# Retention heads of a decoder pair: keys left out by a Gram matrix per head, and the values of all heads made ahead of the queries

## The chip, the cores and the metric

One core of one Trainium2 chip. The metric is the device time of one execution in microseconds. Times of the trace are microseconds from the start of the span of one profiled execution.

## The reference

Two layers on 2,048 tokens (8 sequences of 256) of width 512: a cross attention, a feed-forward layer with weights rounded to eight bits, a retention layer and a mixture of experts. The change is in the retention, with four heads of 128 columns and a context of as many tokens:

```python
Q = jnp.einsum('bshd,hde->bshe', xh, Wh)
K = jnp.einsum('bshd,hde->bshe', kh, Wh)
V = jnp.einsum('bshd,hde->bshe', vh, Wh)
scores = jnp.einsum('bshe,bthe->bhst', Q, K) / jnp.sqrt(jnp.float32(hd))
masked = scores * Dn[None, :, :, :]
A = jnp.maximum(jnp.abs(masked.sum(axis=0)), 1.0)
O = jnp.einsum('hst,bthe->bshe', A, V).reshape(b, s, dim)
```

The context is both kh and vh, so K and V are equal. Dn is a table of decay factors with zeros over the diagonal; the scores are summed over the sequences, so that there is one A per head for all of them. xh is the normalised residual stream.

## The kernel before

Every engine has one program, and semaphores alone order them. The feed-forward layer runs first, in four groups of 512 tokens; VectorE then adds its last result (`add_down`), and the rows of the last group are normalised in `rows_normalise`, turned by TensorE (`transpose_group`, into banks 0 to 3 of PSUM) and split into f16 high and low parts (`split_hi` on ScalarE, `split_lo` on VectorE). The groups ahead of it have been turned by DMA during the feed-forward layer.

The retention goes head by head over all 2,048 tokens, in four groups of 512, a PSUM bank each (0 to 3). `keys` (line 723) multiplies the turned context `ctxT` by Wh in f32 and gives the keys turned, which ScalarE copies to `kT` (`copy_projections`, line 1037). `values` (line 730) turns them back with the identity matrix, and ScalarE copies them to `v`. `queries_scores` (line 737) makes the queries in f16 parts, three matmuls a group, waits until all four copies to `qT` are done, and makes the scores in f32: eight matmuls of 256 columns into bank 4 and eight of 128 into bank 5. VectorE (line 1374) multiplies the scores by `decay` and writes `weightT`. `outputs` (line 754) multiplies these weights by the values, into banks 6 and 7, and VectorE copies the results over `ctxT` of the same head. Heads 1 to 3 run in a loop on every engine. TensorE's order in it is keys h, outputs h-1, values h, queries and scores h. GpSimd hands over the Wh of the next head in `wh_head` (line 531).

Around it: ScalarE and VectorE split Wh, and later the gate and output weights `wgo_f32`, into high and low parts (lines 1035, 1055, 1364, 1369). SyncE loads Wh and these weights at about 182 us, `decay` and three small tables when the feed-forward layer is done, and then stores rows of padding to `sorted_x`. Behind the retention a stage by tiles starts with `gate_project(0)` and the outputs of the last head.

A semaphore that counts copies starts with the free places of its buffers, so `room(s, n)` stands for a free place and `done(s, n)` for the end of step n.

## Time and profile before

| | |
|---|---|
| median of 3 runs | 952.25 us (952.03 to 954.46) |
| the profiled execution | 954.08 us, span 952.3 us |
| mean granted clock of TensorE | 0.951 |
| TensorE, matmuls | 837.1 us busy (88%) |
| TensorE, weight loads | 438.0 us (46%) |
| VectorE, ScalarE, GpSimd | 488.4, 281.0, 287.8 us |
| HBM | 135 GB/s over the span |

PE is TensorE's matmuls, PEld its weight loads, which run beside them; DVE is VectorE, ACT ScalarE, POOL GpSimd, SP SyncE. A duration of a matmul in the trace reaches from its start to its last result and overlaps with the next ones, so the pace is read from the distance of starts. A granted clock of 1.00 is 2.4 GHz and 0.50 is 1.2 GHz. In a timeline, x16 is the number of records put into one line, and the bracket at its end is the idle time ahead of it with what ended it.

### The profile page before, as it was taken

What the parts mean: (1) busy time and instruction counts of PE and PEld (TensorE: products, weight loads), DVE (VectorE), ACT (ScalarE), POOL (GpSimd) and SP (SyncE); (2) the same over time, 40 slices, a digit from 0 to 9 for tenths busy, and PEclk for the clock granted to TensorE, in tenths of its full rate; (3) what the DMA queues carried; (4) which work ended last, traced back from release to release, by engine and by line L of the source; (5) the groups of instructions that cost most, each with busy time, mean ns of one, the idle gap of its engine ahead of it and who ended that gap; (6) DMA issues with size and microseconds to landing.
All of it is one profiled execution on the core that took longest, in us unless ns stands there. A gap on an engine that the chain in (4) does not pass through costs nothing. (4 is left out here: it accounts for less than half of the span.)

```text
span 952.3 us, 12947 instructions
## 1 busy us (share of the span) xinstructions
PE 837.1 (88%) x4135; PEld 438.0 (46%) x4135; DVE 488.4 (51%) x871; ACT 281.0 (30%) x454; POOL 287.8 (30%) x244
## 2 busy tenths in 40 slices
PE   4788777899999999779997997997994999999993
PEld 3555432344444444355553443443452555555551
DVE  4489688657878695642226888652220211211220
ACT  1221222135545545522312222211110322332331
POOL 1011044300110010000006775146311555555555
PEclk9989998899999999979998999997995999999998
DMA  9911023427979979493014777644899788979984
GB/s 302 348 62 61 10 100 88 126 90 226 247 230 258 263 201 267 160 348 115 0 50 110 190 182 184 205 169 185 208 412 293 121 129 130 135 130 131 134 120 61
DMA packets 189940, 161.50 MB, mean 170 GB/s; under 512 B 141248, under 2 KB 155328, under 8 KB 189888
## 3 DMA queue, kind: packets, MB, share of 16 engines
q1 hardware_dynamic: 172832, 129.05, 50.8%
q0 software_dynamic: 14944, 22.85, 12.0%
q10 hardware_dynamic: 2112, 8.91, 2.4%
q8 instruction: 33, 0.54, 0.2%
q14 instruction: 19, 0.16, 0.0%
HBM read 70.85 MB, written 57.35 MB: 135 GB/s over the span
## 5 line engine op out<-in xcount | busy, mean ns | idle before, releaser
L685 PE MATMUL bank<-xT,wq 128*128 128x512 f16 (+1 forms) x768 | 175.5, 382 | 2.6 <-DVE xT L1256 2.6
L602 POOL DMA_INDIRECT out<-xn,tail x78 | 121.2, 1554 | 119.9 <-ACT xn L1133 51.5
L897 PE MATMUL bank<-experts,xgT 128*128 x468 | 142.2, 317 | 2.2 <-DMA xgT<-sorted_x 2.2
L898 PE MATMUL bank<-experts,xgT 128*128 x468 | 142.1, 317 | 0.0
L685 PEld LDWEIGHTS bank<-xT,wq 128*128 128x128 f16 x768 | 75.7, 99 | 96.4 <-issue 4.7
L1613 DVE SCALAR_TENSOR_TENSOR th<-bank,tg 128x352 f32<-128x352 f32 x39 | 20.5, 525 | 154.3 <-ACT tg L1122 154.3
L915 PE MATMUL bank<-experts,thT 128*128 x351 | 84.1, 386 | 13.6 <-DMA thT<-th_parts 12.6
L698 PE MATMUL bank<-wq,fT_hi 128*128 128x512 f16 x192 | 76.2, 397 | 19.4 <-DVE fT_lo L1317 16.6
L498 POOL TENSOR_SCALAR vareps<-meanvar 128x2 f32<-128x2 f32 (+1 forms) x16 | 6.0, 377 | 288.0 <-DVE meanvar L1240 216.6
L698 PE MATMUL bank<-wq,fT_lo 128*128 128x512 f16 x192 | 76.1, 396 | 0.0
L842 PE MATMUL bank<-xT,sw_split 128*128 128x512 f16 (+1 forms) x288 | 66.0, 391 | 6.7 <-DVE hp L1486 6.7
L1312 DVE SCALAR_TENSOR_TENSOR fused<-bank,scales,silu 128x512 f32<-128x512 f32 x48 | 35.7, 745 | 49.4 <-issue 32.2
L897 PEld LDWEIGHTS bank<-experts,xgT 128*128 128x128 f16 x468 | 46.3, 99 | 30.3 <-issue 3.1
L898 PEld LDWEIGHTS bank<-experts,xgT 128*128 128x128 f16 x468 | 46.3, 99 | 27.3
L915 PEld LDWEIGHTS bank<-experts,thT 128*128 128x128 f16 x351 | 34.7, 99 | 51.7 <-issue 16.7
L1122 ACT ACTIVATE tg<-bank 128x352 f32<-128x352 f32 x39 | 18.1, 464 | 131.0 <-PE bank L898 131.0
L799 PE MATMUL bank<-wgo_hi,zT 128*128 128x512 f16 x128 | 43.5, 403 | 12.0 <-DMA zT<-z_parts 11.9
L1007 ACT ACTIVATE fT_hi<-fused 128x512 f16<-128x512 f32 x48 | 30.0, 626 | 69.8 <-DVE fused L1312 69.8
L1301 DVE SCALAR_TENSOR_TENSOR unit_split<-unit_f,unit_split 128x1088 f16<-128x1088 f32 x36 | 46.2, 1284 | 8.0 <-ACT unit_split L991 7.9
L842 PEld LDWEIGHTS bank<-xT,sw_split 128*128 128x128 f16 (+1 forms) x288 | 31.3, 110 | 39.8 <-DVE hp L1486 7.2
L996 ACT ACTIVATE silu<-bank,scales 128x512 f32<-128x512 f32 x48 | 32.9, 686 | 51.6 <-PE bank L685 51.4
L991 ACT ACTIVATE unit_split<-unit_f 128x1088 f16<-128x1088 f32 x36 | 39.8, 1106 | 21.2 <-DMA unit_f<-in_experts 21.0
(198 smaller groups left out, 1290.7 us busy)
## 6 DMA issues: line engine op xcount, KB each, us to landing
unit_f<-in_experts SPq DMA_DIRECT2D x36, 544.0 KB, 4.8
split_w<-unit_split SPq DMA_DIRECT2D x36, 544.0 KB, 3.8
sorted_x<-pad_row SPq DMA_DIRECT2D x3, 3341.0 KB, 25.5
raw<-in_ffn SPq DMA_DIRECT2D x12, 768.0 KB, 4.5
experts<-split_w ACTq DMA_DIRECT2D x4, 2176.0 KB, 23.2
experts<-split_w SPq DMA_DIRECT2D x16, 272.0 KB, 3.2
experts<-split_w SPq DMA_DIRECT2D x2, 2176.0 KB, 20.0
x_res<-in_x SPq DMA_DIRECT2D x8, 512.0 KB, 10.2
```

The costliest lines, as they stand in the source:

```text
L602: pool.indirect_dma_start(o, bass.IndirectOffsetOnAxis(tail[:, i, 0:1], 0), ty[:, i % YR, half[h]], None, compute_op=ALU.add,).then_inc(t_ ...
L685: last = pe.matmul(bank[at][:], wq[:, c, (t * KC + k) * P:(t * KC + k + 1) * P], part[:, k, bass.ds(g * GW, GW)], start=(k == 0 and part i ...
L698: last = pe.matmul(bank[4 + i][:], part[:, c % FR, i * P:(i + 1) * P], wq[:, c, 2 * DIM:QW], start=(c == 0 and part is fT_hi), stop=(c == ...
L799: last = pe.matmul(bank[4 + t % 2][:], zT[:, t % 2, part * KC + k, :], w[:, 1, k, :], start=(k == 0 and n == 0), stop=(k == KC - 1 and n = ...
L842: last = pe.matmul(bank[at][0:rows, :], w1_part(w, k, t * HID + c * P, rows), part[:, k, m * GW:(m + 1) * GW], start=(k == 0 and i == 0), ...
L897: pe.matmul(bank[2 * half][:, 0:HID], rows, experts[:, home, at:at + HID], start=first, stop=end)
L898: last = pe.matmul(bank[2 * half + 1][:, 0:HID], rows, experts[:, home, at + HID:at + 2 * HID], start=first, stop=end)
L915: last = pe.matmul(bank[4][:], thT[:, half, part * 3 + c, :], block[:, :, w, 2 * HID + c * P:2 * HID + (c + 1) * P], start=(c == 0 and n = ...
L991: act.activation(unit_split[:, slot, 0, :], unit_f32[:, slot, :], ACT.Copy, scale=WS).then_inc(u_hi, 1)
L996: act.activation(silu[:, slot, :], bank[slot][:], ACT.Silu, scale=gscale[:, c:c + 1]).then_inc(b_silu, 1)
L1301: dve.scalar_tensor_tensor(unit_split[:, slot, 1, :], unit_f32[:, slot, :], WS, unit_split[:, slot, 0, :], ALU.mult, ALU.subtract).then_in ...
L1312: dve.scalar_tensor_tensor(fused[:, c % 2, :], bank[2 + slot][:], uscale[:, c:c + 1], silu[:, slot, :], ALU.mult, ALU.mult).then_inc(b_fus ...
```

## The change

With G = Wh times Wh transposed for each head, the scores x Wh (c Wh)^T are x G c^T. The changed kernel makes the four matrices G once (`grams`, from the transposed Wh that a new input `whT` brings), splits them into f16 parts, multiplies the rows by G where it multiplied them by Wh (`queries`), and makes the scores against `ctxT` itself. `keys`, `kT`, `wh_head` and GpSimd's copies are gone. The values are made directly: a tile of 128 tokens of `ctxT` is the stationary operand and Wh the moving one, 16 matmuls of 128 by 128 a head in f32. The values of heads 0, 1 and 2 and the Gram matrices come ahead of the last group's transposes, those of head 3 behind them and in banks 4 to 7; each head has its own buffer `v[h]`. From then on TensorE's order is queries h, outputs h-1, scores h, written out for the heads, and the scores wait for the copies of the queries group by group. The splitting of the gate and output weights moves behind the queries on ScalarE and behind the outputs of heads 0 and 1 on VectorE.

```diff
--- before.py
+++ after.py
@@ -81,7 +81,7 @@
         with ExitStack() as late:
             xn_all = sb(late, "xn_all", [P, TILES, ROW], U32)
         ctxT = sb(top, "ctxT", [P, KC, TOK], F32)
-        sb(top, "two_slots", [P, BLOCK - KC * TOK], F32)
+        whT = sb(top, "end_of_slot_1", [P, BLOCK - KC * TOK], F32)
         with ExitStack() as early:
             ctx_nat = sb(early, "ctx_nat", [P, TILES, DIM], F32)
         xT = sb(top, "xT", [P, 2 * KC, TOK], F16)
@@ -141,11 +141,10 @@
         ret = ExitStack()
         wgo_f32 = sb(ret, "wgo_f32", [P, 2, KC, DIM], F32)
         wh_f32 = sb(ret, "wh_f32", [P, HEADS, P], F32)
-        wh_head = sb(ret, "wh_head", [P, P], F32)
-        wh_hi = sb(ret, "wh_hi", [P, HEADS, P], F16)
-        wh_lo = sb(ret, "wh_lo", [P, HEADS, P], F16)
-        kT = sb(ret, "kT", [P, TOK], F32)
-        v = sb(ret, "v", [P, TILES, P], F32)
+        sb(ret, "gap", [P, P], F32)
+        gram_hi = sb(ret, "gram_hi", [P, HEADS, P], F16)
+        gram_lo = sb(ret, "gram_lo", [P, HEADS, P], F16)
+        v = [sb(ret, f"v{h}", [P, TILES, P], F32) for h in (0, 3)]
         decay = sb(ret, "decay", [P, ROWT, HEADS, SEQ], F32)
         qT = sb(ret, "qT", [P, TOK], F32)
         scaled = sb(ret, "scaled", [P, SEQ + P], F32)
@@ -161,6 +160,10 @@
         gn_vareps = sb(ret, "gn_vareps", [P, TILES], F32)
         gn_rstd = sb(ret, "gn_rstd", [P, TILES], F32)
         y_norm = sb(ret, "y_norm", [P, DIM], F32)
+        with ExitStack() as over_products:
+            sb(over_products, "end_of_down", [P, 88], F32)
+            for h in (1, 2):
+                v.insert(h, sb(over_products, f"v{h}", [P, TILES, P], F32))
         y_gamma = sb(ret, "y_gamma", [P, DIM], F32)
         y = sb(ret, "y", [P, DIM], F32)
         w_relu = sb(ret, "w_relu", [P, DIM], F32)
@@ -392,6 +395,7 @@
                 turn_parts(1, i, i)
             sp.wait_ge(w_quant, done(w_quant, FC - 1))
             sp.dma_start(wh_f32[:], wh_in).then_inc(weights_loaded, 16)
+            sp.dma_start(whT[:], whT_in.rearrange("e h d -> e (h d)")).then_inc(weights_loaded, 16)
             sp.dma_start(wgo_f32[:, 0], wg_in.rearrange("(k p) n -> p k n", p=P)).then_inc(weights_loaded, 16)
             sp.dma_start(wgo_f32[:, 1], wo_in.rearrange("(k p) n -> p k n", p=P)).then_inc(weights_loaded, 16)
 
@@ -521,14 +525,9 @@
                 group_inverse(g + 1, nb)
                 group_inverse(g - 1, nr)
             group_inverse(GROUPS - 2, nr)
-            pool.wait_ge(weights_loaded, 48)
-            pool.tensor_copy(wh_head[:], wh_f32[:, 0, :]).then_inc(c_head, 1)
             group_inverse(GROUPS - 1, nr)
             pool.wait_ge(b_resid, TILES)
             pool.memset(weightT[:], 1.0).then_inc(filled, 1)
-            with pool.Fori(1, HEADS) as h:
-                hold(pool, c_proj, h * 12 - 8)
-                pool.tensor_copy(wh_head[:], wh_f32[:, h, :]).then_inc(c_head, 1)
 
             def group_deviation(t):
                 pool.wait_ge(g_vareps, t + 1)
@@ -720,40 +719,46 @@
             down_chunk(GROUPS - 1, FC - 1)
 
 
-            def keys(h):
-                pe.wait_ge(c_head, h + 1)
+            def values(h, first_bank):
                 for i in range(GROUPS):
-                    pe.wait_ge(c_copied, room(c_copied, h * 12 + i))
-                    pe.matmul(bank[i][:], wh_head[:], ctxT[:, h, i * GW:(i + 1) * GW],
-                              start=True, stop=True).then_inc(c_proj, 1)
-
-            def values(h):
+                    if h < 3:
+                        pe.wait_ge(c_copied, room(c_copied, GROUPS * h + i))
+                    for j in range(GT):
+                        t = GT * i + j
+                        last = pe.matmul(bank[first_bank + i][:, j * P:(j + 1) * P], ctxT[:, h, t * P:(t + 1) * P],
+                                         wh_f32[:, h, :], start=True, stop=True)
+                    last.then_inc(c_proj, 1)
+
+            def grams():
+                pe.wait_ge(b_scaled, done(b_scaled, TILES - GT))
+                for h in range(HEADS):
+                    head = slice(h * P, (h + 1) * P)
+                    last = pe.matmul(bank[4][:, head], whT[:, head], whT[:, head], start=True, stop=True)
+                last.then_inc(c_gram, 1)
+
+            def queries(h):
                 for i in range(GROUPS):
-                    pe.wait_ge(c_copied, done(c_copied, h * 12 + i))
-                    for j in range(GT):
-                        last = pe.transpose(bank[i][:, j * P:(j + 1) * P], kT[:, (GT * i + j) * P:(GT * i + j + 1) * P], ident[:])
-                    last.then_inc(c_proj, 1)
-
-            def queries_scores(h):
-                for i in range(GROUPS):
-                    pe.wait_ge(c_copied, room(c_copied, h * 12 + 8 + i))
-                    for n, (w, part) in enumerate(((wh_hi, xT_hi), (wh_hi, xT_lo), (wh_lo, xT_hi))):
+                    pe.wait_ge(c_copied, room(c_copied, GROUPS * (HEADS + h) + i))
+                    for n, (w, part) in enumerate(((gram_hi, xT_hi), (gram_hi, xT_lo), (gram_lo, xT_hi))):
                         last = pe.matmul(bank[i][:], w[:, h, :], part[:, h, i * GW:(i + 1) * GW],
                                          start=(n == 0), stop=(n == 2))
                     last.then_inc(c_proj, 1)
-                pe.wait_ge(c_copied, done(c_copied, h * 12 + 11))
+
+            def scores(h):
                 pe.wait_ge(c_masked, room(c_masked, h))
                 for b in range(BATCH):
-                    pe.matmul(bank[4][:, 0:SEQ], kT[:, b * SEQ:b * SEQ + P], qT[:, b * SEQ:(b + 1) * SEQ],
+                    if b % 2 == 0:
+                        pe.wait_ge(c_copied, done(c_copied, GROUPS * (HEADS + h) + b // 2))
+                    pe.matmul(bank[4][:, 0:SEQ], ctxT[:, h, b * SEQ:b * SEQ + P], qT[:, b * SEQ:(b + 1) * SEQ],
                               start=(b == 0), stop=(b == BATCH - 1))
                 for b in range(BATCH):
-                    last = pe.matmul(bank[5][:, 0:P], kT[:, b * SEQ + P:(b + 1) * SEQ], qT[:, b * SEQ + P:(b + 1) * SEQ],
+                    last = pe.matmul(bank[5][:, 0:P], ctxT[:, h, b * SEQ + P:(b + 1) * SEQ], qT[:, b * SEQ + P:(b + 1) * SEQ],
                                      start=(b == 0), stop=(b == BATCH - 1))
                 last.then_inc(c_scores, 1)
 
             def outputs(h):
                 pe.wait_ge(c_weights, h + 1)
-                vv = v[:].rearrange("p (b j) e -> p j b e", j=ROWT)
+                vv = v[h][:].rearrange("p (b j) e -> p j b e", j=ROWT)
                 for j in range(ROWT):
                     for half in range(2):
                         o = 2 * j + half
@@ -763,24 +768,26 @@
                                              vv[:, m, 4 * half:4 * half + 4, :], start=(m == 0), stop=(m == ROWT - 1))
                         last.then_inc(c_o_ps, 1)
 
-            keys(0)
-            values(0)
-            pe.wait_ge(c_copied, done(c_copied, 7))
+            pe.wait_ge(weights_loaded, 64)
+            values(0, 0)
+            grams()
+            values(1, 0)
+            values(2, 0)
+            pe.wait_ge(c_copied, done(c_copied, 3 * GROUPS - 1))
             transpose_group(GROUPS - 1, nr)
-            pe.wait_ge(nr["lo"], done(nr["lo"], 1))
             pe.wait_ge(c_lo, 1)
             pe.wait_ge(b_scaled, done(b_scaled, TILES - 1))
-            pe.wait_ge(filled, 2)
+            values(3, 4)
+            pe.wait_ge(nr["lo"], done(nr["lo"], 1))
             for i in range(2):
                 pe.wait_ge(p_turned[i], 16 * GT * (GROUPS - 1))
-            queries_scores(0)
-            with pe.Fori(1, HEADS) as h:
-                keys(h)
+            queries(0)
+            pe.wait_ge(filled, 2)
+            scores(0)
+            for h in range(1, HEADS):
+                queries(h)
                 outputs(h - 1)
-                values(h)
-                queries_scores(h)
-
-
+                scores(h)
 
             def gate_project(t):
                 pe.wait_ge(g_w, room(g_w, t))
@@ -809,7 +816,6 @@
                                          start=(k == 0 and i == 0), stop=(k == KC - 1 and i == 2))
                 return last
 
-            pe.wait_ge(c_copied, done(c_copied, HEADS * 12 - 1))
             pe.wait_ge(c_lo, 3)
             gate_project(0)
             outputs(HEADS - 1)
@@ -1031,32 +1037,36 @@
                 ffn_group(g)
             ffn_group(GROUPS - 1, b_rows=False, units=(EXPERTS + 1) * KC - (GROUPS - 2) * FC)
 
-            act.wait_ge(weights_loaded, 48)
-            act.activation(wh_hi[:], wh_f32[:], ACT.Copy, scale=WS).then_inc(c_hi, 1)
-
-            def copy_projections(h, items):
-                for i in items:
-                    if i == 0:
-                        act.wait_ge(c_scores, room(c_scores, h))
-                    if i == GROUPS:
-                        act.wait_ge(c_o_ps, room(c_o_ps, 4 * h + 3))
-                    act.wait_ge(c_proj, h * 12 + i + 1)
-                    at = slice(i % GROUPS * GW, (i % GROUPS + 1) * GW)
-                    dst = (kT[:, at], v[:].rearrange("p t e -> p (t e)")[:, at], qT[:, at])[i // GROUPS]
-                    act.activation(dst, bank[i % GROUPS][:], ACT.Copy,
-                                   scale=1.0 / WS if i >= 2 * GROUPS else 1.0).then_inc(c_copied, 1)
+            def copy_values(h, first_bank):
+                for i in range(GROUPS):
+                    act.wait_ge(c_proj, GROUPS * h + i + 1)
+                    act.activation(v[h][:, GT * i:GT * (i + 1), :].rearrange("p t e -> p (t e)"), bank[first_bank + i][:],
+                                   ACT.Copy).then_inc(c_copied, 1)
+
+            def copy_queries(h):
+                if h:
+                    act.wait_ge(c_scores, done(c_scores, h - 1))
+                for i in range(GROUPS):
+                    act.wait_ge(c_proj, GROUPS * (HEADS + h) + i + 1)
+                    act.activation(qT[:, i * GW:(i + 1) * GW], bank[i][:], ACT.Copy, scale=1.0 / WS).then_inc(c_copied, 1)
 
             act.wait_ge(b_down, done(b_down, GROUPS * FC - 1))
             for i in range(2):
                 act.wait_ge(p_turned[i], 16 * GT * (GROUPS - 1))
-            copy_projections(0, range(2 * GROUPS))
-            act.wait_ge(b_scaled, done(b_scaled, TILES - 1))
+            copy_values(0, 0)
+            act.wait_ge(c_gram, 1)
+            act.activation(gram_hi[:].rearrange("p h d -> p (h d)"), bank[4][:], ACT.Copy, scale=WS).then_inc(c_hi, 1)
+            for i in range(2):
+                act.wait_ge(u_stored[i], 16 * ((EXPERTS + 1) * KC // 2 + 1))
+            copy_values(1, 0)
+            copy_values(2, 0)
+            split_hi(GROUPS - 1, nr, 1)
+            copy_values(3, 4)
+            copy_queries(0)
             for i in range(2):
                 act.activation(wgo_hi[:, i], wgo_f32[:, i], ACT.Copy, scale=WS).then_inc(c_hi, 1)
-            split_hi(GROUPS - 1, nr, 1)
-            copy_projections(0, range(2 * GROUPS, 3 * GROUPS))
-            with act.Fori(1, HEADS) as h:
-                copy_projections(h, range(3 * GROUPS))
+                copy_queries(i + 1)
+            copy_queries(HEADS - 1)
 
             def relu_gate(t):
                 act.wait_ge(g_w_ps, t + 1)
@@ -1358,20 +1368,18 @@
 
             dve.wait_ge(b_resid, TILES)
             rows_stats(GROUPS - 1, nr)
+            rows_normalise(GROUPS - 1, nr)
             dve.wait_ge(c_hi, 1)
             for i in range(2):
                 dve.wait_ge(p_turned[i], 16 * GT * (GROUPS - 1))
-            dve.scalar_tensor_tensor(wh_lo[:], wh_f32[:], WS, wh_hi[:], ALU.mult, ALU.subtract).then_inc(c_lo, 1)
-            rows_normalise(GROUPS - 1, nr)
+            dve.scalar_tensor_tensor(gram_lo[:].rearrange("p h d -> p (h d)"), bank[4][:], WS,
+                                     gram_hi[:].rearrange("p h d -> p (h d)"), ALU.mult, ALU.subtract).then_inc(c_lo, 1)
             split_lo(GROUPS - 1, nr, 1)
-            dve.wait_ge(c_hi, 3)
-            for i in range(2):
-                dve.scalar_tensor_tensor(wgo_lo[:, i], wgo_f32[:, i], WS, wgo_hi[:, i], ALU.mult, ALU.subtract).then_inc(c_lo, 1)
-
-            dve.wait_ge(weights_loaded, 96 + 16)
+
+            dve.wait_ge(weights_loaded, 112 + 16)
             oT = ctxT[:].rearrange("p h (b j e) -> p h b j e", j=ROWT, e=P)
             dve.wait_ge(filled, 2)
-            with dve.Fori(0, HEADS) as h:
+            for h in range(HEADS):
                 dve.wait_ge(c_scores, done(c_scores, h))
                 dve.tensor_tensor(scaled[:, 0:SEQ], bank[4][:, 0:SEQ], decay[:, 0, h, :], ALU.mult)
                 dve.tensor_tensor(scaled[:, SEQ:], bank[5][:, 0:P], decay[:, 1, h, P:SEQ], ALU.mult).then_inc(c_masked, 1)
@@ -1388,6 +1396,10 @@
                         dve.wait_ge(c_o_ps, done(c_o_ps, 4 * h + o))
                         dve.tensor_copy(oT[:, h, 4 * half:4 * half + 4, j, :],
                                         bank[6 + half][:].rearrange("p (b e) -> p b e", e=P)).then_inc(c_o_copied, 1)
+                if h < 2:
+                    dve.wait_ge(c_hi, h + 2)
+                    dve.scalar_tensor_tensor(wgo_lo[:, h], wgo_f32[:, h], WS, wgo_hi[:, h], ALU.mult,
+                                             ALU.subtract).then_inc(c_lo, 1)
 
             o_tile = ctxT[:].rearrange("p h (t e) -> p t h e", e=P)
 
```

## Rows read from the trace of the kernel before

**Rows 1.** the page's table of engines: busy us, share of the span, instructions
```profile
PE 837.1 (88%) x4135; PEld 438.0 (46%) x4135; DVE 488.4 (51%) x871; ACT 281.0 (30%) x454; POOL 287.8 (30%) x244
```

**Rows 2.** windows, second head: us, busy per engine, granted clock, DMA share, GB/s
```profile
443.98:464.81 20.83, 20.14 (x87) 12.26 (x85) 4.38 (x9) 6.74 (x12) 0.30 (x1) 1.00 0.00 0
```

**Rows 3.** timeline, TensorE in the head loop: start us, length us, engine, line, operation
```profile
438.64 3.72 PE L747 MATMUL bank<-qT,kT 128*128 128x256 f32 x16 [0.69 <-ACT qT L1046]
442.19 1.95 PE L750 MATMUL bank<-qT,kT 128*128 128x128 f32 x16
443.98 3.60 PE L727 MATMUL bank<-ctxT,wh_head 128*128 x8
447.41 7.03 PE L762 MATMUL bank<-v,weightT 128*128 128x512 f32 x16
454.28 1.91 PE L734 MATMUL bank<-ident,kT 128*128 128x128 f32 x16
456.03 0.59 PE L741 MATMUL bank<-xT,wh_hi 128*128 x2
458.40 0.38 PE L741 MATMUL bank<-xT,wh_lo 128*128 x1
459.47 3.72 PE L747 MATMUL bank<-qT,kT 128*128 128x256 f32 x16 [0.69 <-ACT qT L1046]
485.64 0.38 PE L790 MATMUL bank<-wgo_hi,xT 128*128 128x512 f16 x1
```

**Rows 4.** timeline of the opening, all engines
```profile
395.11 3.60 PE L727 MATMUL bank<-ctxT,wh_head 128*128 128x512 f32 x8
396.25 0.60 ACT L1046 ACTIVATE kT<-bank 128x512 f32<-128x512 f32 x1 [3.63 <-PE bank L727]
405.56 2.08 DVE L1246 TENSOR_SCALAR xn<-x_res,meanvar,rstd 128x512 f32<-128x512 f32 x4 [1.24 <-POOL rstd L500]
406.88 3.65 PE L670 MATMUL pair<-ident,xn 128*128 128x128 f32 x16 [6.42 <-DVE xn L1246]
411.62 1.29 DVE L1256 TENSOR_TENSOR xT<-pair,xT 128x512 f16<-128x512 f32 x2 [0.42 <-ACT xT L981]
423.15 2.31 PE L727 MATMUL bank<-ctxT,wh_head 128*128 x5
```

**Rows 5.** windows in the opening
```profile
410.00:415.00 5.00, 2.56 (x8) 0.86 (x7) 4.58 (x5) 1.56 (x2) 0.00 (x0) 0.50 1.05 347
415.00:420.00 5.00, 4.31 (x18) 2.66 (x17) 2.31 (x2) 1.85 (x4) 0.00 (x0) 0.92 1.06 357
```

**Rows 6.** weight loads of the scores' second half: timeline, then by line L750
```profile
441.98 1.97 PEld L750 LDWEIGHTS bank<-qT,kT 128*128 128x128 f32 x16
L750 PEld LDWEIGHTS bank<-qT,kT x64: 190/192/192, 421.1 to 485.4; 128*128 128x128 f32 x64
```

**Rows 7.** timeline, VectorE and ScalarE in the head loop
```profile
445.79 0.28 DVE L1384 TENSOR_TENSOR weightT<-floored,scaled 128x128 f32<-128x128 f32 x1
454.59 0.69 DVE L1389 COPY ctxT<-bank 128x512 f32 x1 [1.02 <-PE bank L762]
456.87 2.54 ACT L1046 ACTIVATE qT<-bank 128x512 f32<-128x512 f32 x4
```

**Rows 8.** by line, low parts of the gate weights
```profile
L1369 DVE SCALAR_TENSOR_TENSOR wgo_lo<-wgo_f,wgo_hi x2: 2280/2282/2284, 412.8 to 415.0; 128x2048 f16<-128x2048 f32 x2
```

**Rows 9.** loads: the DMA view's row, then instructions by line and timeline
```profile
beta<-in_beta SPq DMA_DIRECT2D x1, 256.0 KB, 6.2
L418 SPq DMA_DIRECT2D beta<-in_beta x1: 432/432/432, 402.1 to 402.1; - x1
L404 SPq DMA_DIRECT2D unit_f<-in_experts x36: 431/572/1520, 183.6 to 382.7; - x36
L991 ACT ACTIVATE unit_split<-unit_f x36: 1098/1110/1112, 204.3 to 389.5; 128x1088 f16<-128x1088 f32 x36
495.29 0.37 SPq L429 DMA_DIRECT2D sw_split<-split_w  x1
```

10 lines of the change are left out of this document (5 added, 5 removed).

## The prediction

> **What bounds the kernel now.** I read the page's table of engines first: TensorE is busy for 88% of the span and VectorE for 51% [rows 1], so the question is whether the retention stage too is bound by TensorE. The three passes of its head loop answer that. The first starts at 423.15 us, the second at 443.98, and the matmul behind the last scores starts at 485.64, two passes of 20.83 us later [rows 3, 4]. In the second of them TensorE is busy 20.14 us, VectorE 4.38 and ScalarE 6.74, at a granted clock of 1.00 and with no DMA at all [rows 2]. The timeline of TensorE splits the 20.83 us by the starts of its groups [rows 3]. Keys take 443.98 to 447.41 (3.43 us, 8 passes), outputs to 454.28 (6.87, 16 passes), transposes to 456.03 (1.75, 16 passes), the twelve query matmuls 2.58 (eleven steps of 0.215 between 456.03 and 458.40), then a stall of 0.86 until 459.47, and the scores 5.34 (438.64 to 443.98, the same in each head). The stall is the wait for the last copy of qT. An f32 matmul runs as two passes here: the keys are four matmuls and eight records.
>
> The stretch ahead of the loop, from the first keys at 395.11 to 423.15, is bound otherwise [rows 4]. TensorE is out of work after its first head's values and waits for the normalised rows of the last group until 406.88, then for the split of their transposes, over at 411.62 plus 1.29, until about 413. In between the granted clock has fallen to 0.50, the 1.2 GHz level, and in the stretch from 415 to 420 it is back for most of the time (0.92) [rows 5]. So a gain in matmul time counts in full in the loop, but in the opening only where something else isn't late.
>
> **The change part by part.** Keys go: 3.43 us a head [rows 3]. Transposes of the keys go: 1.75 us a head. What comes instead are values made directly, per head 16 matmuls of 128 by 128 in f32, that is 32 passes, each with a weight load of its own. The same shape stands in the second half of the scores, where every pass also has its own load: 16 loads follow each other in 1.97 us, the last one lasting 0.19, so one starts every 0.119 us [rows 6]. The matmuls of that group start every 0.112 us (442.19 to 443.98, 16), since they eat up a small lead of the loads. A long series should run at the pace of the loads: 32 times 0.119 is 3.80 us a head. The lower bound is 0.112 (3.58). The upper bound is a load that isn't hidden, 0.190 [rows 6] plus 0.112, so 0.302 (9.7 us); I take 0.119 as the row of the very shape.
>
> All values move ahead of the first queries. The loop then holds per head queries 2.58, outputs 6.87 and scores 5.34, together 14.79 us. The stall of 0.86 goes too: queries of head h now run ahead of the outputs of head h-1, so the copies of qT (2.54 us for four on ScalarE, [rows 7]) lie beside 6.87 us of outputs. Is the cover for the weights of head h-1 long enough, now that the keys no longer stand there? VectorE has the last weights at 445.79 plus 0.28, that is 2.09 us after TensorE left them at 443.98 [rows 7]; with 0.1 for the signal this is 2.2, and the queries cover 2.58. Nothing is late, with 0.4 us to spare. If that cover were gone, it would cost at most the 2.2 us a head. Three heads: 62.49 us (423.15 to 485.64) becomes 3 times 14.79, or 44.37. **Gain 18.12 us.**
>
> The opening is a schedule of its own. From 395.11: values of head 0 (3.80) to 398.91; four Gram matmuls, eight passes, 0.95, to 399.86; values of heads 1 and 2 (7.60) to 407.46. These copies take ScalarE 0.60 each [rows 4] against 0.95 of TensorE for a bank, so they keep pace; the last starts about 0.3 after TensorE's end and is over at 408.3. Only then may the transposes start, about 408.4, since they reuse those banks. The rows they need are there: normalising started at 405.56 and takes 2.08, to 407.64 [rows 4]. So the wait for the rows is replaced by values already under way, and the new late one is the last value copy, 0.8 us after the rows. Transposes 1.75 at full clock, to 410.15. Values of head 3 (3.80) to 413.95; under them lies the split of the transposes, which before was over 2.38 us after the last transpose (410.53, 3.65 after 406.88; VectorE ends at 412.91) and now would be at about 412.6, so it is hidden. Queries of head 0 to 416.53, and no stall, because scores now start as each copied group comes; four copies of 0.635 need less than the scores that read them. Scores 5.34, to 421.87. Before it was 423.15. **Gain 1.28 us**, although 16.15 us of matmuls are put in for 5.18 taken out (keys and transposes of head 0).
>
> Work moved to VectorE, ScalarE and the queues: the copy of the Gram matrices and its low part are one ScalarE instruction of the shape of a value copy (0.60) and one VectorE instruction of the size of those that split the transposes (1.29 for two, 0.65) [rows 4], in place of two on Wh of the same shapes. The first stands between value copies, where ScalarE has 0.35 us of slack a bank; the second is over at about 408.4 and is awaited only at 410.15. The two low parts of the gate weights (2.28 us each, [rows 8]) now stand after outputs 0 and 1 on VectorE; behind them is queued the reading of scores 1 and 2. After outputs VectorE needs 0.31 plus 0.69 for its last copy [rows 7], and 2.28, together 3.3, while scores take 5.34: hidden, 2 us to spare, and otherwise paid 1 for 1. The high parts on ScalarE stand behind the copies of qT 0 and 1; even at 2.28 each they end before the scores beside them do. SyncE gets one more load, whT, of 256 KB; another of that size took 0.43 us to issue and 6.2 to land [rows 9]. It stands ahead of the two gate weight loads and the unit loads and pushes them back by about 0.5 us of issue. The first unit load is issued at 183.6 and first read at 204.3 [rows 9], 20 us later, so the push costs nothing. The decay table and what is loaded with it are awaited by VectorE ahead of its first scores at about 422. The last of these is beta, issued at 402.1 and landed 6.2 later: over by 408.4. GpSimd loses four copies of Wh that nobody need miss. The loops over heads are written out, so each head's code is new to the engines. The loop's first pass, new to them too, took 20.83 us (423.15 to 443.98) as the later ones did, so I take 0, with 1 us either way as its bound.
>
> **Sum.** 18.12 and 1.28 are 19.40 us. The profiled execution took 954.08 us, with a span of 952.3, so it would take 934.7 with a span of 932.9. It lies 1.83 above the median of the runs, 952.25, and by the median the forecast is 932.8. What follows the stage is unchanged and only starts earlier; the padding rows that are stored under the stage are off the queues by 443.98 [rows 2], and the next stage's first transfer, issued at 495.29 [rows 9], would come at 476, so they don't meet.
>
> **The rivals.**
> Clock falls in the opening. The idle time of 6.42 us before the old transposes ended at half clock (the sixteen transposes took 3.65 us against 1.91 for sixteen of the same size in the loop) [rows 3 to 5]; the new gap is 0.9 us, and the stall of 0.86 in each head left the clock at 1.00 [rows 2, 3]. Against me speaks that the loop never shows narrow f32 passes for 11 us on end. If it falls at the transposes for as long as before (from 406.88 to about 415.5, 8.6 us, as the 0.92 of the stretch from 415 has it), that much time does half the work: 4.3 us lost, 937.1. Chance 0.11.
>
> Weight loads aren't hidden: this one ends slower. All new matmuls have one load per 128 columns. If each load waited for the matmul ahead of it, a pass would take 0.302 us instead of 0.119, over 4 times 32 plus 8, or 136, passes: 24.9 us more, so 957.7. It turns the sign from 0.262 us a pass (19.4 by 136, on top of 0.119). The scores' loads speak against it, lasting 0.190 and yet starting every 0.119 [rows 6]. Chance 0.03. By the Trainium skill ("TensorE: Matmul & The Clock Gate", Part 3, "The mechanism") a weight load overlaps matmuls in flight only if their row groups differ, and these use all rows; the same page allows a background weight buffer, and the trace agrees with that second statement. An estimate from its P/1.2 ns for a load (107 ns) would give 0.219 a pass and about 946.
>
> The change doesn't do all it says: the weights of head h come after the queries are through, because the signals are slower than 0.1, or ScalarE's order holds the bank copies back. Then a stall of up to 2.2 us stands in each of three heads: 6.6 lost, 939.4. The 0.4 to spare and ScalarE's 6.74 busy of 20.83 [rows 2] speak against. Chance 0.05.
>
> The opening is paced by something I have as hidden, say the last copies or the row split, and takes 2 us more: 934.8. Chance 0.05; it lies in the range.
>
> **How the numbers follow.** My forecast has 0.76, with its own range 931.5 to 935 (bounds of 0.112 a pass, 1 us for the code, and what executions of before differ by, 952.03 to 954.46). The range of 931.0 to 937.5 takes in the clock rival and the slow opening, and leaves out the late weights and the unhidden loads, 0.08, and some tail. A measurement of this kernel can tell about 0.3%, 2.9 us, from no change. Only the unhidden loads give slower (0.03); 0.02 for same, for a mix of rivals; faster 0.95.
>
> **What would show it.** In the changed trace: value passes that start every 0.119 us (32 in 3.8 us); a head period of 14.8 us on TensorE; no idle time on the scores for qT; the transposes at about 408.4 with a granted clock of 1.00 and the first scores over at about 421.9; the gate projection's first matmul at about 466.2 in place of 485.64. A clock of 0.50 between 405 and 415, a wait of TensorE on the weights ahead of outputs, or passes at 0.2 and over would make it wrong.

## The result and the profile after

| | before | after |
|---|---|---|
| median | 953.36 us (4 runs, 952.03 to 954.97) | 929.51 us (4 runs, 928.38 to 930.79) |
| profiled execution | 954.08 us, span 952.3 | 928.38 us, span 926.6 |
| first retention matmul to first gate projection | 395.11 to 485.64: 90.53 | 395.34 to 465.08: 69.74 |
| from there to the end of the span | 466.66 | 461.52 |

The ratio is 0.9755, 95% interval 0.9727 to 0.9784. The change is faster, as forecast, but the result lies 1.5 us under the low end of my range. The retention (the stretch of the third row) gained 20.79 us where I had 19.40; in this pair of executions the stages behind it, whose code is the same, were 5.14 us shorter as well.

The page of the changed kernel, its span and its table of engines (before: [rows 1]):

```profile
span 926.6 us, 12792 instructions
PE 823.8 (89%) x4175; PEld 437.5 (47%) x4175; DVE 488.5 (53%) x871; ACT 272.2 (29%) x438; POOL 282.6 (31%) x240
```

TensorE is busy 13.3 us less (837.1 before) and VectorE as long as before (488.4). The timeline of TensorE in the changed kernel, through the opening and to the first gate projection (start us, length us, engine, line, operation, records, idle time ahead; before: [rows 3, 4]):

```profile
395.34 3.73 PE L728 MATMUL bank<-wh_f,ctxT 128*128 128x128 f32 x32
398.91 1.06 PE L736 MATMUL bank<-end_of_slot 128*128 128x128 f32 x8
399.80 7.31 PE L728 MATMUL bank<-wh_f,ctxT 128*128 128x128 f32 x64
...
407.80 1.97 PE L669 MATMUL pair<-ident,xn 128*128 128x128 f32 x16 [0.69 <-ACT v L1043]
409.60 3.74 PE L728 MATMUL bank<-wh_f,ctxT 128*128 128x128 f32 x32
413.17 0.59 PE L743 MATMUL bank<-xT,gram_hi 128*128 128x512 f16 x2
...
415.76 3.62 PE L752 MATMUL bank<-qT,ctxT 128*128 128x256 f32 x16
419.22 1.95 PE L755 MATMUL bank<-qT,ctxT 128*128 128x128 f32 x16
421.00 0.60 PE L743 MATMUL bank<-xT,gram_hi 128*128 128x512 f16 x2
...
465.08 0.38 PE L797 MATMUL bank<-wgo_hi,xT 128*128 128x512 f16 x1
```

L728 is the direct values, L736 the Gram matrices, L669 the transposes, L743 the queries, L752 and L755 the scores. The opening is the schedule that I had laid out, with the values and Gram matrices a little shorter than forecast and the transposes a little longer (1.80 us to the next matmul for 1.75): values of head 0 in 3.57 us (395.34 to 398.91), the Gram matrices in 0.89, values of heads 1 and 2 until 406.95 (7.15). TensorE then waits 0.69 us idle for the last value copy, transposes from 407.80, and head 3's values follow at 409.60. The queries start at 413.17 without a wait, the scores at 415.76, and the head loop at 421.00, where before it was 423.15 (counted from the first retention matmul, 25.66 us for 28.04). The clock in that stretch (windows; busy us of TensorE, its weight loads, VectorE, ScalarE, GpSimd, then granted clock, DMA share, GB/s; before it was 0.50 and 0.92, [rows 5]):

```profile
410.00:415.00 5.00, 5.00 (x39) 4.04 (x39) 2.47 (x4) 4.08 (x7) 0.00 (x0) 1.00 1.06 363
415.00:420.00 5.00, 5.00 (x29) 4.21 (x27) 0.00 (x0) 3.26 (x4) 0.00 (x0) 1.00 1.06 364
```

VectorE and ScalarE in the opening of the changed kernel, by the timeline:

```profile
405.54 2.08 DVE L1256 TENSOR_SCALAR xn<-x_res,meanvar,rstd 128x512 f32<-128x512 f32 x4 [1.58 <-POOL rstd L504]
...
407.15 0.60 ACT L1043 ACTIVATE v<-bank 128x512 f32<-128x512 f32 x1 [0.30 <-PE bank L728]
407.55 0.68 DVE L1375 SCALAR_TENSOR_TENSOR gram_lo<-bank,gram_hi 128x512 f16<-128x512 f32 x1
...
409.98 2.48 DVE L1266 TENSOR_TENSOR xT<-pair,xT 128x512 f16<-128x512 f32 x4 [1.76 <-ACT xT L987]
```

The rows' normalising begins at 405.54 as before. The last value copy ends at 407.75 and the transposes start 0.05 later. The low part of the Gram matrices (407.55, 0.68 us) and the splits (409.98 to 412.46) lie under TensorE's work. One head of the loop, all engines but the weight loads:

```profile
435.70 0.59 PE L743 MATMUL bank<-xT,gram_hi 128*128 128x512 f16 x2
...
436.60 2.48 ACT L1051 ACTIVATE qT<-bank 128x512 f32<-128x512 f32 x4 [10.42 <-PE bank L743]
...
437.29 0.28 DVE L1392 TENSOR_TENSOR weightT<-floored,scaled 128x128 f32<-128x128 f32 x1
...
438.29 7.03 PE L767 MATMUL bank<-v,weightT 128*128 128x512 f32 x16
...
445.15 3.62 PE L752 MATMUL bank<-qT,ctxT 128*128 128x256 f32 x16
445.35 0.69 DVE L1397 COPY ctxT<-bank 128x512 f32<-128x512 f32 x1 [1.03 <-PE bank L767]
445.96 2.28 DVE L1401 SCALAR_TENSOR_TENSOR wgo_lo<-wgo_f,wgo_hi 128x2048 f16<-128x2048 f32 x1
```

Queries 435.70 to 438.29, outputs to 445.15, scores to 450.39: 14.69 us a head, and TensorE is never idle. The last weights are ready at 437.57, 0.7 us before the outputs want them; the copies of qT end at 439.08, 6 us before the scores; the low part of a gate weight ends at 448.24, 2 us before VectorE is wanted again. By line, the direct values (lengths min/median/max in ns):

```profile
L728 PEld LDWEIGHTS bank<-wh_f,ctxT x128: 190/192/193, 395.1 to 413.0; 128*128 128x128 f32 x128
L728 PE MATMUL bank<-wh_f,ctxT x128: 273/276/276, 395.3 to 413.1; 128*128 128x128 f32 x128
```

A load lasts 192 ns, as in the scores [rows 6], yet 64 passes started between 399.80 and 406.95, one every 0.112 us.

### The profile page after: what moved, and what is told of

Same layout as the page of the kernel before. It is cut to its first block and busy times, and to the rows that moved or that the text cites. A ratio compares the mean times of both kernels' runs of the same rounds, so it can differ in the third digit from the quotient of the medians.

```text
span 926.6 us, 12792 instructions
## 1 busy us (share of the span) xinstructions
PE 823.8 (89%) x4175; PEld 437.5 (47%) x4175; DVE 488.5 (53%) x871; ACT 272.2 (29%) x438; POOL 282.6 (31%) x240
## 5 line engine op out<-in xcount | busy, mean ns | idle before, releaser
L903 PE MATMUL bank<-experts,xgT 128*128 x468 | 140.2, 313 | 2.5 <-DMA xgT<-sorted_x 2.1
L904 PE MATMUL bank<-experts,xgT 128*128 x468 | 140.2, 313 | 0.0
L806 PE MATMUL bank<-wgo_hi,zT 128*128 128x512 f16 x128 | 43.4, 402 | 10.2 <-DMA zT<-z_parts 10.0
```

The source lines that it names most:

```text
L806: last = pe.matmul(bank[4 + t % 2][:], zT[:, t % 2, part * KC + k, :], w[:, 1, k, :], start=(k == 0 and n == 0), stop=(k == KC - 1 and n = ...
L903: pe.matmul(bank[2 * half][:, 0:HID], rows, experts[:, home, at:at + HID], start=first, stop=end)
L904: last = pe.matmul(bank[2 * half + 1][:, 0:HID], rows, experts[:, home, at + HID:at + 2 * HID], start=first, stop=end)
```

## The experiments

Further runs of the kernel before beside these experiments, on four chips, had medians of 952.21, 953.91, 952.73 and 953.15 us (26, 17, 17 and 17 runs) and lay anywhere from 946.57 to 957.1. Times of different chips are therefore compared by their ratio to the kernel before.

**Both kernels again, unchanged.**

> The kernel before once more, unchanged, for a second trace of it. The changed kernel's trace gains 20.79 us between the last feed-forward matmul and the first gate projection and 5.1 us behind it, where no line changed (466.66 us before, 461.52 after). Theory A (the 5.1 us are the spread of the later stages, where the clock falls and transfers end by chance): the stretch behind the first gate projection is not 466.7 us again but anything from 462 to 467, and the ratio to the other runs of before is 1.000 within 0.2%. Theory B (these stages are lastingly slower in the kernel before, for a cause that the change takes away): it is 465 us or more again, with the last group of output projections again at 4.4 us and the wait for the first turned expert rows again at 20 us.

> The changed kernel once more, unchanged, for a second trace and more times. The retention stretch by my forecast gives 19.4 us, by the first trace 20.8. Theory A: the median lies 21 to 22.5 us under before, ratio 0.976 to 0.978, and the stretch behind the first gate projection is as spread as before's (461 to 466). Theory B: 23.5 to 24.5 us under before, ratio about 0.975, and that stretch is 461 to 463 again. In both the retention stretch itself is 69.7 us again, within 0.2.

> The changed kernel once more, on the chip of the three others, for their comparison and for the difference between chips: ratio 0.976 again, the stretch from the last feed-forward matmul to the first gate projection 69.9 to 70.0 us.

> The kernel before for a third trace. The stages behind the first gate projection took 466.7 and 461.5 us in the two traces at hand and 461.5 to 463.3 in three of the changed kernel; the medians ask for 464.5 against 463. If the two kernels share one spread, this one falls anywhere from 461.5 to 467 us; the retention is 90.7 to 90.8 again.

> As before_trace_3, a fourth trace of the kernel before: later stages from 461.5 to 467 us, retention 90.7 to 90.8. In which of the parts (output projections, routing, shared expert, first expert tile, other tiles, end) the spread sits is what the four show together.

> The changed kernel for a fourth trace: retention 69.9 to 70.0, later stages 461.5 to 464 if it sits low by nature, up to 467 if it shares the spread of the kernel before.

before_again has the ratio 0.999 (0.9974 to 1.0007), after_again 0.976 (0.9736 to 0.9783), after_third 0.9772 (0.9746 to 0.9799). From each trace the start of the retention, its length to the first gate projection, and the rest of the span, us:

| trace | starts | retention | rest | execution |
|---|---|---|---|---|
| before | 395.11 | 90.53 | 466.66 | 954.08 |
| before_again | 395.72 | 90.55 | 461.53 | 949.57 |
| before_trace_3 | 395.65 | 90.58 | 461.97 | 949.93 |
| before_trace_4 | 396.55 | 90.52 | 462.83 | 951.66 |
| after | 395.34 | 69.74 | 461.52 | 928.38 |
| after_again | 394.67 | 69.75 | 463.28 | 929.49 |
| after_third | 395.19 | 69.75 | 463.16 | 929.96 |
| after_trace_4 | 396.44 | 69.75 | 463.01 | 931.00 |

The retention hardly varies: 20.8 us between the two kernels in every pair. The rest varies: 461.5 to 466.7 and 461.5 to 463.3, means 463.25 and 462.74. Theory B, a lasting gain of 5 us behind the retention, has fallen; it was the one long execution of before. The mean executions of the four traces differ by 21.6 us (951.31 and 929.71): 20.8 by the retention, 0.35 by its start and 0.5 by the rest.

The eight traces also show in which stages the rest differs. From the first gate projection to the first matmul of the shared expert (`sw_split`) before took 110.5 to 110.6 us in three traces and 112.25 in the first, the changed kernel 110.03 to 110.09; to the first expert matmul it is 214.50 to 215.06 (217.14 in the first) against 214.03 to 214.27. So at that point the changed kernel is ahead by a further 0.2 to 1.0 us (3 against the first trace of before). Behind it comes a gap of 10 to 11 us, in which TensorE waits for the first turned `thT`, and there the traces split once more. The first two down projections of expert tiles in before and in before_again:

```profile
724.53 4.02 PE L915 MATMUL bank<-experts,thT 128*128 x9 [10.85 <-DMA thT<-th_parts]
...
737.23 2.10 PE L915 MATMUL bank<-experts,thT 128*128 x9
```

```profile
722.74 4.02 PE L915 MATMUL bank<-experts,thT 128*128 x9 [11.06 <-DMA thT<-th_parts]
...
733.10 2.10 PE L915 MATMUL bank<-experts,thT 128*128 x9
```

They start 12.70 us apart in the one and 10.36 in the other. Two more traces of the kernel before have 10.4 and after has 10.5, the three other traces of the changed kernel 12.4 to 12.8. The granted clock in before was 0.50 from 725 to 735, in before_again 0.79 and then 1.00. Of the 5.1 us by which the first trace of before is longer than before_again, 1.7 lie in the output projections, 0.9 from there to the first expert matmul and 2.3 here. The changed kernel was slow here in three traces of four.

**One part of the change, the wait by groups, in the kernel before.**

```diff
-                pe.wait_ge(c_copied, done(c_copied, h * 12 + 11))
                 pe.wait_ge(c_masked, room(c_masked, h))
                 for b in range(BATCH):
+                    if b % 2 == 0:
+                        pe.wait_ge(c_copied, done(c_copied, h * 12 + 8 + b // 2))
```

> The kernel before with one part of the change: the scores wait for the copies of the queries group by group instead of for all four. It prices the stall alone. The stall is 0.86 us a head and four heads have it: 3.4 us faster (ratio 0.9964), the head period 19.97 us in place of 20.83. Rival: the stall is only passed on, because the keys of the next head then come earlier and wait for something; then less than 1 us.

Ratio 0.9957 (0.9934 to 0.998), about 4 us by the times; its trace shows 2.3 in the retention. TensorE in its head loop:

```profile
438.36 3.62 PE L748 MATMUL bank<-qT,kT 128*128 128x256 f32 x16
441.82 1.95 PE L751 MATMUL bank<-qT,kT 128*128 128x128 f32 x16
443.60 1.88 PE L727 MATMUL bank<-ctxT,wh_head 128*128 x4
```

A head takes 19.88 us (423.72 to 443.60), and the scores 5.24 (438.36 to 443.60) instead of the 5.34 of [rows 3]: when they follow without a pause they are 0.1 shorter. So the stall is worth 0.95 a head, of which I had counted 0.86. In the trace the three heads of the loop gained 2.86 us; the opening was 0.5 longer than before, although the stall had gone there too, since head 0's queries and scores ran longer at half clock (retention 88.21 us).

**The direct values, twice.** The output is the same.

```diff
-                        last = pe.matmul(bank[first_bank + i][:, j * P:(j + 1) * P], ...
+                        for _ in range(2):
+                            last = pe.matmul(bank[first_bank + i][:, j * P:(j + 1) * P], ...
```

> The changed kernel with every value matmul made twice, the second over the first; the output is the same. It prices the direct values: 64 more matmuls of 128 by 128 in f32, 128 more passes. By the trace of the changed kernel (64 passes start within 407.1 less 399.8 us, about 0.112 a pass) it loses 14.3 us. By the pace that I predicted from the weight loads, 0.119, it loses 15.2. If weight loads were not hidden (0.302), 38.7. Retention goes from 69.8 us to 84.1.

Ratio 0.9918 (0.9894 to 0.9943), 15 us over the changed kernel's 0.976. In the trace the retention is 84.04 us, 14.30 more, for 128 passes: 0.1117 each. The values of heads 1 and 2 and the transposes behind them:

```profile
401.81 14.46 PE L729 MATMUL bank<-wh_f,ctxT 128*128 128x128 f32 x128
416.96 1.97 PE L669 MATMUL pair<-ident,xn 128*128 128x128 f32 x16 [0.69 <-ACT v L1044]
```

128 passes in one run of 14.46 us keep the pace, so 0.112 isn't a lead that is used up within a short series, and the unhidden load (0.302) is out.

**The values back in the loop.** Queries h, outputs h-1, values h, scores h; the copies and the counts of the semaphores follow.

```diff
-            values(1, 0)
-            values(2, 0)
-            pe.wait_ge(c_copied, done(c_copied, 3 * GROUPS - 1))
+            pe.wait_ge(c_copied, done(c_copied, GROUPS - 1))
             transpose_group(GROUPS - 1, nr)
...
-            values(3, 4)
...
                 queries(h)
                 outputs(h - 1)
+                values(h, 0)
                 scores(h)
```

> The changed kernel with the values of heads 1 to 3 made in the head loop, behind the outputs of the head before, instead of ahead of the last group's transposes and behind them; Gram matrices and direct values stay. It takes the filling of the opening away. Theory (the opening had idle time of TensorE and half its clock, which the values fill): the three heads give 3 times 3.6, or 10.7 us, to the loop, and the opening gives back nearly nothing, since it waits for the normalised rows as before: about 11 to 12 us slower than the changed kernel, near 941, with an idle time of 6 us ahead of the transposes and a clock of 0.50 behind it. Rival (the values cost the same wherever they stand, as TensorE is the bound in both places): 0 to 1 us slower.

Ratio 0.9903 (0.9878 to 0.9928), 13.6 us over the changed kernel; by the trace the retention is 81.84 us, 12.10 more. TensorE in the opening and in the loop:

```profile
406.54 3.65 PE L669 MATMUL pair<-ident,xn 128*128 128x128 f32 x16 [6.90 <-DVE xn L1260]
...
412.78 1.01 PE L748 MATMUL bank<-xT,gram_hi 128*128 128x512 f16 x2 [2.59 <-issue]
...
424.64 7.03 PE L773 MATMUL bank<-v,weightT 128*128 128x512 f32 x16
431.51 3.73 PE L733 MATMUL bank<-wh_f,ctxT 128*128 128x128 f32 x32
435.08 3.62 PE L757 MATMUL bank<-qT,ctxT 128*128 128x256 f32 x16
...
442.91 7.03 PE L773 MATMUL bank<-v,weightT 128*128 128x512 f32 x16
```

The idle time ahead of the transposes is back (6.90), they take 3.65 us at half clock, and the values stand in the loop with 3.57 (431.51 to 435.08). So 10.7 us of values for heads 1 to 3 cost nothing in the opening and give 1.4 on top: the rival is out. The 1.4 is a net figure. Without these values the transposes start 0.93 us earlier, counted from the first retention matmul, the queries come 0.87 later behind them, and at half clock the queries last 1.44 longer (4.03 us to the scores against 2.59).

**The clock of the opening alone, in the kernel before.** Nine idle f32 matmuls of 512 columns.

```diff
             pe.wait_ge(c_copied, done(c_copied, 7))
+            pe.wait_ge(b_scaled, done(b_scaled, TILES - 1))
+            keep_busy(6)
             transpose_group(GROUPS - 1, nr)
+            keep_busy(3)
             pe.wait_ge(nr["lo"], done(nr["lo"], 1))
```

> The kernel before with nine idle matmuls (identity times a part of the context, f32, 512 columns, 0.86 us each, results unused) put into the two waits of the opening: six ahead of the last group's transposes, three behind them; the output is the same. It prices the clock alone. If the opening's half clock is what the changed kernel also got rid of: transposes in 1.75 us instead of 3.65, queries of head 0 in 2.6 instead of 3.9, together 2.5 to 3 us faster (ratio 0.997), and a granted clock of 1.00 from 405 to 420. Rival (the opening is paced by the copies and splits on ScalarE and VectorE, whatever the clock): under 0.5 us.

Ratio 0.9956 (0.994 to 0.9971), about 4 us by the times. TensorE (L773 is the idle matmuls):

```profile
404.09 5.42 PE L773 MATMUL bank<-ctxT,ident 128*128 128x512 f32 x12 [0.91 <-ACT v L1053]
409.51 2.01 PE L670 MATMUL pair<-ident,xn 128*128 128x128 f32 x16
411.36 2.74 PE L773 MATMUL bank<-ctxT,ident 128*128 128x512 f32 x6
414.24 0.60 PE L741 MATMUL bank<-xT,wh_hi 128*128 128x512 f16 x2
...
417.69 3.72 PE L747 MATMUL bank<-qT,kT 128*128 128x256 f32 x16 [0.69 <-ACT qT L1053]
```

The transposes take 1.85 us to the next matmul and the queries with their stall 3.45, where before it was 4.84 (412.97 to 417.81). From the start of the transposes to that of the queries it is 4.73 us for 6.09. The retention is 87.69, 2.84 less. So the clock alone is worth 2.8 us in this opening. The changed opening gained 2.38: besides the clock, the work put in and taken out cost it some 0.5 us net.

**The new load alone.** whT added to the kernel before, read by nobody.

> The kernel before with the new input and its load (256 KB, on SyncE between those of Wh and the gate weights) and nothing that reads it. It prices that load and the shift that one more array gives to all buffers in HBM. Load hidden, as forecast: ratio 1.000 within 0.2%, retention 90.7 us. If the residual of 2 us behind the retention came with the arrays' places in HBM: about 2 us faster, with the later stages at 463 us or less.

Ratio 0.9992 (0.997 to 1.0013): the load is hidden, and a shift of the arrays in HBM does nothing that shows. The interval alone would still allow the 2 us that I asked about, but the rest of the span in its trace was 465.6 us, not 463 or less. Its retention was 89.14 us where I expected 90.7. TensorE in its opening:

```profile
406.21 3.65 PE L673 MATMUL pair<-ident,xn 128*128 128x128 f32 x16 [6.42 <-DVE xn L1249]
412.29 0.61 PE L744 MATMUL bank<-xT,wh_hi 128*128 128x512 f16 x2 [2.44 <-DVE xT L1259]
...
415.74 3.72 PE L750 MATMUL bank<-qT,kT 128*128 128x256 f32 x16 [0.69 <-ACT qT L1049]
```

The transposes ran at half clock again, but the queries didn't (3.45 to the scores). In before_trace_4 the clock fell and rose at other times too, with no gain: added up from the windows it was at half for about 10.2 us, as in before, and in before_whT for about 6.8. Whether this shorter time is chance or comes with the load, one trace can't tell: the four traces of the kernel before, and that of before_late_busy below, whose opening is the same, all have 90.5 us. In the changed kernel the clock of the opening was 1.00 in each of four traces.

**More work ahead of the later stages.** The twelve matmuls of the first gate projection repeated 8 times and twice (results overwritten).

```diff
             pe.wait_ge(c_lo, 3)
+            for _ in range(8):    # 2 in after_shift_5
+                for k in range(KC):
+                    for part, w in ((xT_hi, wgo_hi), (xT_hi, wgo_lo), (xT_lo, wgo_hi)):
+                        pe.matmul(bank[0][:], part[:, k, 0:P], w[:, 0, k, :], start=True, stop=True)
             gate_project(0)
```

> The changed kernel with 96 more matmuls of 512 columns (8 times the 12 of the first gate projection, their results overwritten) ahead of the first gate projection: 20.6 us of busy work, which puts the later stages back to the time at which they started before the change; the output is the same. Theory A: the shift is all that is lost, 20.7 us, within the spread of 1.5. Theory B in the form that the later stages depend on when they start: 23 to 26 us lost, as the 3 to 5 us behind the first gate projection are given back too.

> As after_shift, with 24 more matmuls in place of 96: 5.15 us of busy work ahead of the first gate projection. after_shift lost 24.85 us for 20.6 us of work. Theory A (chance of the execution): 5.2 us, give or take 1, lost. Theory B (the later stages depend on when they start, from the program's start): the loss differs from 5.2 by more than 1.5 either way. Theory C (such extra work costs 20% more than its matmuls wherever it stands): 6.2 us.

Ratios 1.0024 (1.0003 to 1.0045) and 0.9868 (0.9846 to 0.989): 25 and 10.3 us lost for 20.6 and 5.15 of work. The retention was as short as ever and the added work took what it should; the later stages, counted from the first gate projection whose result is used, were 467.2 and 466.3 us. This is more than chance, since the times agree with the traces: by their medians both kernels lost 4 to 5 us more than the added work. A later start alone doesn't give it: before_again started these stages at 486.27 and had 461.53, after_values_twice at 477.82 and had 462.98, and by medians (the span less the start in the trace) the kernel before has about 465 for a start at 486 where after_shift has about 467 for a start at 485.5. Only a dependence on the start that goes up and down isn't ruled out. What makes these stages long in the two kernels stays open.

**The clock of the later stages held, in both kernels.** 23, 12, 12 and 46 idle f16 matmuls into a free bank:

```diff
                 if inside(s - 1):
+                    keep_busy({1: 23, TILES - 1: 12, TILES: 12}.get(s, 0), xT_hi[:, 0, 0:P], wgo_hi[:, 0, 0, :])
                     out_project(s - 1)
...
+                if i == 2:
+                    keep_busy(46, before[:], experts[:, HOME[0], 0:512])
                 tile_down(i - 2, older)
```

> The kernel before with 93 idle matmuls (f16, 512 columns, results unused) put into waits behind the retention: 23 ahead of the first output projection, 12 ahead of each of the last two, 46 ahead of the first down projection of an expert tile. They bridge the gaps of 5.1, 2.8, 1.3 to 2.8 and 10 to 17 us after which the clock was found at 1.2 GHz. So far the same later stages took 461.5 to 467.2 us in seven traces. Theory A (the difference of the executions, and 2 us of the measured 22.8 between before and after, is the clock's chance in these gaps): 3 to 6 us faster than before, the runs within 3 us of each other in place of 8, and together with after_late_busy a difference of 20.8 (the retention alone). Theory B (the later stages lose by transfers and waits, not by clock): under 1.5 us faster and as spread as before.

> The changed kernel with the same 93 idle matmuls in the same places. Theory A: 3 to 5 us faster than the changed kernel, and 20.8 us (give or take 0.7) faster than before_late_busy. Theory B: under 1.5 us faster, and the difference to before_late_busy is 22.8 again.

Ratios 1.0014 (0.9994 to 1.0034) and 0.976 (0.9735 to 0.9784): no gain in either, and the runs of before lay from 950.53 to 959.32, as spread as ever. The windows around the first expert tile, with the idle matmuls, in before without them, and in before_again without them:

```profile
700.00:740.00 40.00, 35.09 (x184) 18.74 (x183) 5.02 (x9) 5.32 (x10) 6.39 (x6) 0.91 0.95 308
```

```profile
700.00:740.00 40.00, 26.95 (x134) 14.41 (x133) 5.72 (x10) 5.26 (x10) 4.86 (x5) 0.74 0.94 322
```

```profile
700.00:740.00 40.00, 26.50 (x150) 14.81 (x149) 5.55 (x10) 5.91 (x12) 7.96 (x7) 0.87 1.01 314
```

The clock was higher (0.91 against 0.74 in the longest trace of before, but 0.87 in the three others), and the rest of the span still took 463.60 us (950.0 less 486.40) and in after_late_busy 465.68 (929.4 less 463.72). The first two down projections start 10.97 and 11.35 us apart in these two traces, between the 10.4 and the 12.8 without idle matmuls, so in this one place the clock can be part of the difference. Over all the gaps holding it gave nothing, and theory A of these two runs has fallen. That the later stages lose by what their gaps wait for is my reading; no run shortened such a wait. The two kernels with idle matmuls differ by 24 us (medians 954.46 and 930.54), not by the 20.8 that theory A asks for.

**The last wait of the opening taken away**, on top of after_late_busy: values of head 2 into banks 5, 6, 7, 4, the low part of the Gram matrices ahead of the normalising (VectorE's part).

> after_late_busy with one more edit in the opening: the values of head 2 go to banks 5, 6, 7 and 4, so that the last group's transposes needn't wait for their copies, and the low part of the Gram matrices is made ahead of the normalising. TensorE's wait of 0.69 us ahead of the transposes goes, the first scores come 0.8 us earlier. 0.8 us faster than after_late_busy, which the times hardly tell and the trace should.

Ratio 0.9775 (0.9747 to 0.9803), median 931.46 us, not to be told from the changed kernel (930.06) or from after_late_busy (930.54) on the same chip. TensorE:

```profile
399.15 7.31 PE L730 MATMUL bank<-wh_f,ctxT 128*128 128x128 f32 x64
406.30 1.91 PE L669 MATMUL pair<-ident,xn 128*128 128x128 f32 x16
408.05 3.74 PE L730 MATMUL bank<-wh_f,ctxT 128*128 128x128 f32 x32
```

The transposes follow the values without a wait (406.30), and the retention is 68.84 us, 0.9 less than 69.74. The edit does what it should and is lost in the spread of the rest.

## Why the prediction was wrong

In the retention the mechanism was right step by step: keys, transposes and stall gone, direct values in the idle time of the opening, the clock kept, the queries enough cover for the weights, everything moved hidden. Two terms made the number wrong.

**The term that was mis-sized** is "A long series should run at the pace of the loads: 32 times 0.119 is 3.80 us a head". The runs show 0.112, 3.57 a head, in series of 32, 64 and 128 passes. The 0.119 came from the spacing of 16 weight loads that had a lead over their matmuls; the matmuls of the very group started every 0.112, and I took the wrong one of my two bounds. On the path stood 136 passes, 0.97 us. The scores were 5.24 instead of 5.34 without the stall ahead of them, 0.4 over four heads. Together 1.4, from 19.40 to 20.79: the loop gave 18.41 (I had 18.12) and the opening 2.38 (1.28).

**The term that I put at nothing** is "What follows the stage is unchanged and only starts earlier". With 20.8 in place of 19.4 the forecast would have been 931.5, inside my range, and the measured 929.51 is still 2 us below it. So this part, and not the pace, put the result outside. The three comparisons of the unchanged pair give 23.3, 22.9 and 21.7 us (ratios 0.9755, 0.976 and 0.9772), all more than the 20.8 of the retention, although each interval reaches down to about 20.8. The traces place 0.5 us of the surplus in the output projections behind the retention, without a cause; the 5.14 of the first pair were mostly one long execution. One or two microseconds stay open. That I had started from too low a median of before (952.25, later up to 953.91) doesn't explain them: a higher one moves the forecast further away.

**The range** allowed nothing for this. It rested on "what executions of before differ by, 952.03 to 954.46"; three runs were no measure of the spread, and 77 more reached from 946.57 to 957.1. Nor does its low end follow from its own bounds: 932.8 less 0.97 for the pace and 1 for the code is 930.8, where I wrote 931.5 and 931.0.

The rivals: the clock did not fall in the opening (1.00 in the windows), the weight loads are hidden, the weights of head h-1 were ready 0.7 us early, and the opening was not late (2.38 us gained). The rule that a weight load overlaps only matmuls of other row groups (the Trainium skill, "TensorE: Matmul & The Clock Gate", Part 3, "The mechanism") doesn't hold for these loads: 0.192 us long and one every 0.112.

## What to carry to other kernels

Price a new stretch of matmuls by the starts of the matmuls in a row of the same shape, not by the starts of their weight loads, which may run ahead and then close up. Look for the idle time of the bound engine before asking what an edit adds: 10.7 us of values went into an opening that stood idle and then at half clock, and made it 1.4 us shorter than without them. And take the spread of a kernel's executions from many runs before a range is built on it: here one stage was constant to 0.06 us in the traces of a kernel while the stages behind it moved the total by 5.

## What was unexpected of the hardware

- f32 matmuls of 128 by 128 with one weight load a pass of 0.192 us start every 0.112 us, in 128 passes on end (14.46 us). The loads are not their pace.
- Holding the granted clock in gaps of the later stages (mean 0.965 against 0.950 to 0.959 in before) gave no time that the executions show, while in the opening of the retention it gave 2.8 us.
- Behind the same gap of 10 to 11 us the clock came back early in four traces of the two kernels and late in four, and the first two down projections started 10.4 to 10.5 or 12.4 to 12.8 us apart.
- The retention lasted 90.52 to 90.58 us in four traces of the kernel before although its clock fell and rose at other times, and 89.14 once in before_whT, whose queries found the clock back.
